# A two-layer attention kernel: value loads apart from query and key loads, table rows on GpSimd's queue, and the first step's maxima joined ahead of the last output tiles

**Profile.** The page is one execution under the profiler, slowest core; times in us unless marked ns, Lnnn a source line. Parts: engine busy times, 40 slices in busy tenths (PEclk is TensorE's granted clock), DMA queues, the critical chain, the costliest instruction groups (busy, mean ns, idle before and its releaser), DMA issues.

```text
span 2205.6 us, 27530 instructions
## 1 busy us (share of the span) xinstructions
PE 2036.8 (92%) x10480; PEld 845.1 (38%) x10480; DVE 1321.7 (60%) x1709; ACT 994.4 (45%) x2041; POOL 413.7 (19%) x672
## 2 busy tenths in 40 slices
PE   4599979999999999999999999899999999989995
PEld 3243424333333333333333444343354444444432
DVE  3545363658999999999961322224366776776611
ACT  1000010105878878788785110111056666665730
POOL 2010100001111111121121210100023343343520
PEclk9899989998999999999998999999978999988998
DMA  5435753543343353244321424422444554464314
GB/s 185 131 107 160 148 152 105 134 108 85 66 66 48 50 82 48 46 90 79 68 67 38 150 96 129 100 100 84 93 67 65 90 75 73 77 112 88 84 61 156
DMA packets 152691, 207.55 MB, mean 94 GB/s; under 512 B 23536, under 2 KB 96240, under 8 KB 150512
## 3 DMA queue, kind: packets, MB, share of 16 engines
q1 hardware_dynamic: 125504, 162.21, 33.5%
q0 software_dynamic: 23552, 38.32, 6.9%
q10 hardware_dynamic: 3504, 5.27, 0.6%
HBM read 131.25 MB, written 73.40 MB: 93 GB/s over the span
## 4 chain that ended last, share of the span: by engine, by line
PE 76%; DMA 11%; DVE 5%; SPq 4%; issue 2%; ACT 2%; POOL 0%; ACTq 0%; DVEq 0%; POOLq 0%
PE pair L1225 22%; PE bank L1540 17%; PE pair L1484 15%; PE bank L1524 10%; PE bank L1225 8%; DMA arena<-v_ones 4%; SPq L512 3%; DMA wqkv<-v_ones 2%; DMA q_parts<-arena 2%; PE pair L1231 2%; PE pair L1367 1%; DMA v_ones<-arena 1%; PE bank L1240 1%; DVE arena L1075 1%; DVE arena L987 1%
## 5 line engine op out<-in xcount | busy, mean ns | idle before, releaser
L1142 DVE TENSOR_REDUCE mx<-pair 128x2 f32<-128x1024 f32 (+3 forms) x840 | 900.0, 1107 | 198.9 <-PE pair L1231 125.6
L850 ACT ACTIVATE arena<-bank 128x512 f32<-128x512 f32 (+3 forms) x1196 | 594.1, 564 | 246.9 <-PE bank L1524 244.0
L850 ACT ACTIVATE prx<-bank 128x512 f32<-128x512 f32 (+2 forms) x596 | 292.8, 547 | 134.0 <-PE bank L1524 133.4
L1524 PE MATMUL bank<-qst_first,kst_first 50*128 50x512 f32 (+3 forms) x672 | 257.9, 466 | 6.8 <-ACT arena L850 3.8
L1225 PE MATMUL pair<-arena,wqkv 128*128 128x512 f32 x512 | 251.6, 632 | 10.8 <-DVE arena L1075 8.8
L642 POOL DMA_DIRECT2D ctx<-cx x256 | 125.4, 496 | 585.9 <-ACT cx L733 585.2
L1540 PE MATMUL bank<-arena 128*32 128x512 f32 (+3 forms) x1632 | 217.2, 606 | 0.0
L1524 PE MATMUL bank<-qst_third,kst_third 50*128 50x512 f32 (+3 forms) x560 | 211.8, 453 | 2.7 <-ACT arena L850 2.1
L1524 PE MATMUL bank<-qst_second,kst_second 50*128 50x512 f32 (+3 forms) x560 | 210.4, 446 | 0.4 <-DMA qst_second<-mrow 0.3
L1484 PE MATMUL pair<-kst_second,qst_second 48*128 48x512 f32 (+3 forms) x560 | 194.5, 460 | 15.2 <-DMA wqkv<-v_ones 9.7
L808 ACT ACTIVATE arena<-pair,bqk 128x512 fp32r<-128x512 f32 x64 | 44.0, 688 | 353.7 <-PE pair L1225 306.3
(11 more groups left out here) (146 smaller groups left out, 2079.0 us busy)
## 6 DMA issues: line engine op xcount, KB each, us to landing
q_parts<-arena SPq DMA_DIRECT2D x32, 512.0 KB, 3.0
k_parts<-arena SPq DMA_DIRECT2D x32, 512.0 KB, 2.8
v_ones<-arena SPq DMA_DIRECT2D x32, 512.0 KB, 3.2
arena<-v_ones SPq DMA_DIRECT2D x22, 512.0 KB, 10.2
qst_first<-q_parts SPq DMA_DIRECT2D x72, 128.0 KB, 4.5
kst_first<-k_parts SPq DMA_DIRECT2D x72, 128.0 KB, 7.4
wo<-code_halves SPq DMA_DIRECT2D x8, 1024.0 KB
prx<-code_halves SPq DMA_DIRECT2D x8, 1024.0 KB
```

The source lines that it names most:

```text
L850: act.activation(o, banks[score_place(l, 4 * n + k) % B_RING][:, off:], ACT.Exp, scale=SCALE)\
L1142: dve.reduce_max(mx[:, it % 2, half, 2 * side:2 * side + 2, qt:qt + 1], pair[n % 2][:, :, 0:w], AX)\
L1524: pe.matmul(banks[i % B_RING][:, off:], kst[l][st][r:r + BROWS, j, kt * P:(kt + 1) * P], qst[l][st][r:r + BROWS, j, qh * CHUNK + off:(qh + ...
```

**Old kernel.**

| what | value |
|---|---|
| time, median of 3 runs | 2197.38 us (2196.19 to 2201.18) |
| profiled execution | 2207.29 us, span 2205.6 us |
| PE busy | 2036.8 us (92%) |
| DVE busy | 1321.7 us (60%) |
| ACT busy | 994.4 us (45%) |
| POOL busy | 413.7 us (19%) |
| chain that ended last | PE 76%, DMA 11%, DVE 5%, SPq 4% |

**Computes.**

```python
# layer 0
xn = layernorm(x)
x = x + attention(xn, qkvw, qkvb, ow, ob) \
      + xn @ W_base.T + b_base + lora_experts(xn, sparsemax(xn @ W_router.T + b_router))
# layer 1
xn = layernorm(x)
x = x + causal_attention(xn, Wq, bq, Wk, bk, Wv, bv, Wo, bo) \
      + where(norm(xn) > 64, xn @ w8.T, xn @ w4.T) + bias
# w4, w8: weights looked up in tables of 16 and 256 entries per row, by codes of 4 and 8 bits
# that are packed as bit planes in qweight
```

**Modification.** The load of a stage is parted: queries and keys count on one semaphore and are loaded once the transposed scores of the step that used the buffer are issued; values count on another and still wait for that step's last product with the values. The score products wait for the first, the value products for the second. The table loads go from SyncE's queue to GpSimd's. In the first chunk one code plane instead of two stands beside each query or key product, the other eight beside the value and output tiles; the first code store moves to the end of that chunk's query and key stores. The maxima of step 0 stand three or four to a product beside the query, key and value products, none beside the output tiles; they are joined before the output tiles and turned, negated and loaded after tile 2 (layer 0) or tile 0 (layer 1) of them.

```diff
-LOADS = SIDES * (len(Q_ROWS) + len(K_ROWS)) + 1
+LOADS = SIDES * (len(Q_ROWS) + len(K_ROWS))
-FIRST = 3
+FIRST = (3, 4)
+EARLIER = FIRST[0] * QKT
+ROWS_TILE = (2, 0)
...
-                    if l == 0 and i == 0 and ot == QKT // 2 - 1:
-                        code_store(0)
-                    if l == 0 and ot == QKT - 1 and i + 1 < KT:
-                        code_store(i + 1)
-                    slot_tables(l, i, ot)
-                if l == 0 and i == 0:
-                    for r in range(2):
-                        table_load(sp, r)
+                if l == 0 and i + 1 < KT:
+                    code_store(i + 1 if i else 0)
...
                     load(l, 1, 1)
+                    value_load(l, 1, 1)
...
+                    if last and t == ROWS_TILE[l]:
+                        max_rows(l, 0, 0)
+                if l == 0 and i == 0:
+                    code_store(1)
...
+            def value_load(l, it, st):
                 src = vp[l][bass.ds(it, 1)].rearrange("o (k p) w -> p (o k) w", p=P)
-                sp.dma_start(vst[l][st], src).then_inc(s, DMA)
+                sp.dma_start(vst[l][st], src).then_inc(A[l][f"vload{st}"], DMA)
...
-                    max_rows(it + 1, (it + 1) % NSTAGE)
+                    max_rows(l, it + 1, (it + 1) % NSTAGE)
                     if it + NSTAGE < STEPS:
+                        sp.wait_ge(S["s_ready"], START + 4 * nb * (it + 1))
+                        load(l, it + NSTAGE, it % NSTAGE)
                         sp.wait_ge(S["pv_done"], START + nb * (it + 1))
-                        load(l, it + NSTAGE, it % NSTAGE)
+                        value_load(l, it + NSTAGE, it % NSTAGE)
...
+            def slot_tables(i):
+                for g in range((i - 1) * SLOT_COUNT, i * SLOT_COUNT):
+                    for p in slot_picks(g):
+                        r, j = divmod(p, POS)
+                        if j == POS - 1 and r + 2 < KT * POS:
+                            table_load(pool, r + 2)
...
                     residual(l, i)
                     if i + 1 < CHUNKS:
                         row_loads(pool, l, i + 1)
+                    if l == 0 and i == 0:
+                        for r in range(2):
+                            table_load(pool, r)
+                    elif l == 0:
+                        slot_tables(i)
...
+                for q in ("y_out0", "y_out1"):
+                    act.wait_ge(F[l][q], START + DMA * CHUNKS * TT // 2)
                 for n in range(nb * STEPS):
...
-                        if l == 0 and i == 0:
-                            for e in range(2):
-                                code_plane(2 * ot // QKT, 2 * ot % QKT + e, then)
-                        elif l == 0 and i + 1 < KT:
-                            code_plane(i + 1, ot, then)
+                        if l == 0 and i + 1 < KT:
+                            code_plane(i + 1 if i else 0, ot, then)
...
+                        if l == 0 and i == 0:
+                            code_plane(1, t, then)
+                    if not more:
+                        join(l, 0)
...
+                        if not more and t == ROWS_TILE[l]:
+                            negate(l, 0, then)
+                        if l == 0 and i == 0:
+                            code_plane(1, TT + t, then)
...
+                    if g == 0:
+                        pe.wait_ge(S[f"vload{it % NSTAGE}"], START + DMA * (it // NSTAGE + 1))
...
                 pe.wait_ge(F[l]["y_used"], START + TT * CHUNKS)
-                maxima_rows(0)
```

More of the change, by code:

```diff
@@ L376, in program @@
         AN = ("a_ready a_used mm mt mrow mload s_ready e_done p_masked pv_done cx cx_out0 cx_out1 den0 den1 "
-              "rden0 rden1 rden_out0 rden_out1 load0 load1 load2")
+              "rden0 rden1 rden_out0 rden_out1 load0 load1 load2 vload0 vload1 vload2")
         A = [sems(f"a{l}", AN) for l in range(2)]
-        SOFT = ("in", *(f"{n}_in{i}" for n in ("x", "ctx") for i in range(CHUNKS)), "cx_out0", "cx_out1", "den0", "den1", "rden_out0", "rden_out1")
+        SOFT = ("in", "in0", "in1", *(f"{n}_in{i}" for n in ("x", "ctx") for i in range(CHUNKS)), "cx_out0", "cx_out1", "den0", "den1", "rden_out0", "rden_out1")
         counted = [s for group in (D, *F, *A) for n, s in group.items() if n not in SOFT]
@@ L455, in code_store @@
                     sp.dma_start(dst, codeb[32 * j:32 * (j + 1)]).then_inc(D["code_out"], DMA)
[L457 to L463, removed]
             def chunk_stores(l, i, b, c, last=False):
@@ L485, in chunk_stores @@
                       .then_inc(S[f"v_out{t % 2}"], DMA)
-                    slot_tables(l, i, QKT + t)
                 if last:
@@ L494, in chunk_stores @@
                       .then_inc(S[f"y_out{t % 2}"], DMA)
-                    slot_tables(l, i, QKT + TT + t)
+                    if last and t == ROWS_TILE[l]:
+                        max_rows(l, 0, 0)
+                if l == 0 and i == 0:
+                    code_store(1)
             def stored(l, n):
@@ L513, in load, with max_rows @@
                                          src.rearrange("(j e d) t -> e d j t", e=SIDES, d=HD)[side]).then_inc(s, DMA)
+            def value_load(l, it, st):
                 src = vp[l][bass.ds(it, 1)].rearrange("o (k p) w -> p (o k) w", p=P)
-                sp.dma_start(vst[l][st], src).then_inc(s, DMA)
+                sp.dma_start(vst[l][st], src).then_inc(A[l][f"vload{st}"], DMA)
+            def max_rows(l, it, st):
+                sp.wait_ge(A[l]["mrow"], START + it + 1)
+                for n in range(2):
+                    for side in range(SIDES):
+                        r, rows = ROWS * side + SROWS + n, QUAD * QT // SIDES
+                        sp.dma_start(qst[l][st][r:r + 1].bitcast(F32).rearrange("o j (q t) -> o (j q) t", t=P),
+                                     mrow[rows * side:rows * (side + 1), n, :].bitcast(F32)).then_inc(A[l]["mload"], DMA)
             def front_stores(l):
@@ L525, in front_stores @@
                 load(l, 0, 0)
+                value_load(l, 0, 0)
                 for c in range(NCH):
@@ L530, in attention_loads @@
                 S, nb = A[l], len(GROUPS[l])
[L532 to L540, removed]
                 stored(l, CHUNKS)
@@ L543, in attention_loads @@
                 load(l, 2, 2)
+                value_load(l, 2, 2)
                 for it in range(STEPS - 1):
-                    max_rows(it + 1, (it + 1) % NSTAGE)
+                    max_rows(l, it + 1, (it + 1) % NSTAGE)
                     if it + NSTAGE < STEPS:
+                        sp.wait_ge(S["s_ready"], START + 4 * nb * (it + 1))
+                        load(l, it + NSTAGE, it % NSTAGE)
                         sp.wait_ge(S["pv_done"], START + nb * (it + 1))
-                        load(l, it + NSTAGE, it % NSTAGE)
+                        value_load(l, it + NSTAGE, it % NSTAGE)
             front_stores(0)
@@ L887, in one_hot @@
             def one_hot(r):
-                dve.wait_ge(D["in"][r % 2], START + 3 * DMA * (r // 2 + 1))
+                dve.wait_ge(D["in"][r % 2], 3 * DMA * (r // 2 + 1))
                 if r == 0:
@@ L1008, in first_pair_maximum, with join, negate @@
                 dve.reduce_max(mx[:, 0, half, 2 * side:2 * side + 2, qt:qt + 1],
-                               pair[0 if 2 * m >= len(SIDE_UNITS) else 1][:, :, :], AX).then_inc(A[0]["a_used"], 1)
+                               pair[0 if m >= EARLIER else 1][:, :, :], AX).then_inc(A[0]["a_used"], 1)
+            def join(l, it):
+                S = A[l]
+                dve.wait_ge(S["a_used"], START + UNIT_COUNT[l] + 2 * len(TURNS[l]) * it)
+                dve.tensor_tensor(mmx[:, :, :], mx[:, it % 2, 0], mx[:, it % 2, 1], ALU.max).then_inc(S["mm"], 1)
+            def negate(l, it, then):
+                S = A[l]
+                dve.wait_ge(S["mt"], START + it + 1)
+                if it:
+                    dve.wait_ge(S["mload"], START + MLOADS * DMA * it)
+                rows = banks[row_place(l, it) % B_RING][0:QUAD * QT, 0:P]
+                then(dve.tensor_scalar(mrow[:, 0], rows, -1.0, None, ALU.mult))
+                dve.scalar_tensor_tensor(out=mrow[:, 1], in0=rows, scalar=-1.0, in1=mrow[:, 0].bitcast(F32),
+                                         op0=ALU.mult, op1=ALU.subtract).then_inc(S["mrow"], 1)
             def opening(l):
@@ L1034, in chunk, with first_maxima @@
                     beside = iter(range(len(UNITS[1])))
-                    def first_maxima(n=FIRST):
+                    def first_maxima(n=FIRST[1]):
                         if l and not more:
@@ L1041, in first_maxima, with pair_maxima @@
                                 first_maximum(1, k, banks[k % 2])
-                    def pair_maxima(s):
+                    units = iter(range(len(SIDE_UNITS)))
+                    def pair_maxima(n=FIRST[0]):
                         if l == 0 and not more:
-                            for m in range(2 * s, 2 * s + 2):
```

(54 more changed lines are left out.)

**Estimate beforehand.** TensorE was taken to bound the kernel nearly everywhere, so time in which it waits counts. Load waits 24.2, front 10 and clock 8 us sum to 42 us, giving 2155 us, range 2128 to 2180.

**Outcome.** Change in run time: -2.4%.

The changed kernel took 2146.62 us (median of 4 runs, 2138.6 to 2150.61) against 2197.14 us: 50.5 us less, a ratio of 0.9762 with a 95% interval of 0.9728 to 0.9796. Timed again later, with the kernel before beside it, the ratio was 0.9804 (0.9775 to 0.9833).

What follows compares the result with a forecast made beforehand.

Steps and rivals of the forecast that it cites:

- layer 0's front: In layer 0's front, a 17.7 us TensorE wait for a value tile behind two table loads: 10 us won.
- waits in layer 1's attention: TensorE's 13 waits for stage loads in layer 1's attention, none over 3.4 us, all go: 24.2 us.
- clock there: Granted clock in layer 1's attention, 0.89 against 0.98 in layer 0's, partly recovers: 8 us counted of 36.
- first maxima: Joined maxima of step 0 gain little, as TensorE still waits for the last output tile before the attention.
- The way to the slower side: GpSimd issues 14 later table rows late, look-ups wait 6 us each, 84 us: 2239 us; chance of slower 0.06.

**Why the prediction was right, and where its terms were off.**

The prediction was 2155 us with a range of 2128 to 2180; 2146.6 us came. The direction and the main cause were right; all four terms were off in size, one of them also in sign. **The main cause is the parted stage load in layer 1's attention: score products no longer wait for values, which takes about 37 us off that stretch.** Over the profiles this stretch took 507.4, 489.9, 484.1 and 474.8 us where scores wait for values (mean 489.1) and 456.4, 453.7, 453.0, 452.7, 449.9 and 449.0 us where they don't (mean 452.5). With the loads parted and nothing else the kernel took 2148.04 us, 0.9826 of the kernel before timed beside it. The second cause is layer 0's front, about 26 us shorter. That order comes from the lengths of the stretches; by time alone the two can't be ranked, as the kernel with only the table loads, code planes and code stores moved had nearly the same ratio, 0.9832.

| term | predicted, us | in the profiles, us |
|---|---|---|
| waits in layer 1's attention | -24.2 | -19.5 |
| clock there | -8 | -17.1 |
| layer 0's front | -10 | -25.6 |
| first maxima | little | +8.9 |
| sum | -42 | -53.3 (the medians: -50.5) |

That the sum came so near is in part luck: clock and front were together 25 us too small, waits and maxima together 14 us too favourable.

- **All 24.2 us of load waits go: right.** None is left after the change. The mean idle time of TensorE in the stretch is 34.0 us in the four profiles with the wait and 14.5 us in the six without; the other three profiles with the wait had 17 to 22 us of it, so the kernel before's 24.2 us was the top of a spread. The prediction named both the values taken out of the wait and the load's earlier start. The first is enough: with the values taken out and the load started as late as before, no load wait was left and the kernel took 2154.70 us, 0.9853 of the kernel before.
- **The clock gives back 8 us: right in kind, too small.** The same 3888 matmuls take 455.0 us in the mean with the waits and 437.9 us without: 17 us. One wait of the kernel before and matmul rows before and after it, from the timeline of TensorE (start, length, then what; the idle time before in brackets):

```profile
1685.71 1.06 PE L1540 MATMUL bank<-prx,arena 128*32 128x512 f32 x8
...
1687.05 0.39 PE L1484 MATMUL pair<-kst_first,qst_first 48*128 48x512 f32 x1
1687.05 0.39 PE L1524 MATMUL bank<-qst_third,kst_third 50*128 50x512 f32 x1
1690.17 0.79 PE L1484 MATMUL pair<-kst_second,qst_second 48*128 48x512 f32 x1 [2.73 <-DMA wqkv<-v_ones]
1690.17 0.79 PE L1524 MATMUL bank<-qst_third,kst_third 50*128 50x512 f32 x1
...
1691.77 1.93 PE L1540 MATMUL bank<-arena 128*32 128x512 f32 x8
```

and the granted clock around it, in stretches of 10 us (each with its length, then busy us and count of TensorE's matmuls and weight loads, VectorE, ScalarE and GpSimd, then the granted clock, the DMA share and GB/s):

```profile
1682.00:1692.00 10.00, 7.05 (x44) 3.03 (x48) 6.26 (x8) 6.25 (x13) 2.94 (x6) 0.88 0.71 120
1692.00:1702.00 10.00, 10.00 (x57) 3.75 (x49) 5.37 (x7) 3.58 (x9) 1.27 (x2) 0.50 0.02 3
1702.00:1712.00 10.00, 9.73 (x111) 5.55 (x107) 6.41 (x9) 6.46 (x18) 3.61 (x6) 0.93 0.27 51
```

  After a wait of 2.73 us TensorE ran at half its clock (0.50, 1.2 GHz of 2.4) for some 12 us, and eight value products (L1540) took 1.93 us behind the wait where they took 1.06 us before it. So a wait cost its own length and several microseconds behind it. In this trace the eight longest of the 13 load waits, of 1.90 to 3.36 us, were each followed by 7 to 14 us of low clock; in the same part of the attention after the change two such places are left, neither behind a load wait. The Trainium skill says the same in "TensorE: Matmul & The Clock Gate", section "HAM oscillation — how this bites in real kernels": a wait for a DMA between batches of matmuls lets the clock be throttled and the next batch begins at half rate. The trace agrees, with 0.50 right behind the wait.
- **Layer 0's front gains 10 us: too small.** It gained about 26 us up to the first maxima: 349.3 us in the mean of six profiles with tables, code planes and code stores moved, 374.9 us in three with none of them moved. The prediction saw only the queue: a value store behind two table loads. With the table loads on GpSimd's queue and nothing else moved that stretch took 364.7 us, 8 us less than the 372.5 us of a kernel with these loads on SyncE's queue. VectorE no longer waited for a value store, but the table loads now ran beside key stores, ScalarE waited 14.41 us for one of these, and TensorE still waited 8.1 us for a value tile, some 5 of them because of this key store. The Trainium skill's page "DMA: Bandwidth & Descriptors", section "Issuing engines are not separate DMA queues", says that transfers from all queues share the same 16 engines and that another issuing engine saves only issue time. The trace agrees on the sharing: the key stores took 6.6 us to land beside the table loads, and 2.8 us in the kernel with these loads on SyncE's queue. The other 16 us came with the code planes and code stores: the table loads then start behind the key stores, the 8.1 us wait is gone, and the waits of TensorE for query and key tiles that VectorE, busy with two code planes beside each product, emptied late fall from 4.6 to 0.2 us. The prediction counted nothing for that half.
- **The joined maxima of step 0 gain little: they cost about 9 us.** The last chunk of layer 0's front takes 127.1 to 127.4 us in three profiles with the early maxima and 118.0 to 119.9 us in seven without. A pair of scores waits until VectorE has taken the maxima of the pair before, and three pairs to one product leave too little time for that, though VectorE is busy only 72.0 of 127.2 us there: TensorE waits 6.2 us instead of 1.2 us for it. Most of the rest is the clock, 0.95 instead of 0.98, at which the chunk's matmuls take some 4 us longer (120.0 us, against 116.0 with only tables, planes and code stores moved). The wait that the early maxima were to take off the attention's start is replaced by one of the same length for the last output tile, as predicted. On one chip the whole change took 2142.2 us and the kernel without the early maxima 2132.5 us. The intervals of these two overlap, so the cost is shown for the chunk and likely for the whole.
- **The way to the slower side**, look-ups that wait for table rows issued late by GpSimd, hardly came: in layer 0's front VectorE waited 3.6 us in all for a table load after the change and 2.2 us before, and TensorE waited 4.6 us instead of 3.6 us for what VectorE makes of it.

**What to carry to other kernels.**

Give each buffer's load its own semaphore where its readers come at different times: a product that needs queries and keys should not wait for the values that happen to be issued last. Price a recurring short wait of TensorE with the clock behind it, here nearly as much again as the wait itself (17 us beside 20 us). Before a load goes to another queue, look at what it will then run beside: here it left the value stores and met the key stores. When small work is moved beside other products, check that the engine that empties the results keeps up there; thinning out the code planes helped, crowding the maxima hurt.

**What the runs showed of the hardware that was not expected.**

A single wait of 2.73 us was followed by about 12 us at a granted clock of 0.50, although TensorE was busy throughout (10.00 of 10.00 us). The start of layer 1's attention shows it at greater length, and the change leaves that as it was: behind a wait of 2.4 us the granted clock stayed at 0.50 from 1584 to 1616 us after the change, with TensorE busy 30.95 of these 32 us.

The granted clock of layer 1's attention was 0.87, 0.91, 0.91 and 0.93 in four profiles that wait for the loads; the load waits in them added up to 24.2, 21.9, 18.2 and 17.1 us, and the stretch took 507.4, 489.9, 484.1 and 474.8 us. So a comparison of two single profiles overstates or understates the gain of a removed wait by over 10 us here.
